# A GNN layer with edge sums by one-hot matmuls: other node tiling, output tiles finished among the groups, self term moved, count banks in pairs

## What was changed

Node tiles now hold 128 consecutive nodes, so that a tile's aggregate is complete as soon as the groups with its windows are scattered. The output is handled in 15 batches through three buffers (`o_in`): the nine batches of tiles 0 to 35, four tiles each, are finished during groups 19 to 38 (load, add of the self term and two last steps on GpSimd, ReLU, square root and scaling on ACT, statistics on DVE); tiles 36 to 48 follow at the end, mostly on DVE. The self term is computed in groups 3 to 15, two batches of two tiles in each, and its bias is added on GpSimd. The counts of ten steps go to a pair of PSUM banks, two pairs in all, and ACT copies a pair in one instruction; DVE makes one-hots for 30 steps at a time, before 20. Further: the chunks of the first two groups are stored and fetched through a small tensor of their own (`chunk_head`), x is loaded from the queue of the source indices, the adds of beta lie in groups 4 to 8, and the groups are written out, without loops.

```diff
-    FP = N // NT
+    FT = N // NP
+    RT = N - FT * NP
+    PAD = RT // 32 * 32
...
-    UPG = G // US
-    UPB = 4
-    BS = UPB * US
-    BPG = UPG // UPB
+    PS = 2 * US
+    PPG = G // PS
+    BP = 3
+    BS = BP * PS
+    BPG = PPG // BP
...
+    ROW = 2 * EC
+    FIRST = 2 * G + (-2 * G) % CI
+    FCP = FIRST // CI
...
-    last_blocks = [(t, BT) for t in range(0, NT - BT, BT)] + [((NB - 1) * BT, BT // 2), ((NB - 1) * BT + BT // 2, KB[-1] - BT // 2)]
-    LB = len(last_blocks)
-    FIRST_POOL_LN = 3
-    POOL_ADDS = (2, 3, 4)
-    DVE_OUT = (4, 5)
+    def safe_group(t):
+        return min(NG - 1, (NCH - 2 + NP // WIN * (t + 1)) // G)
+
+    out_batches = [(t, 4) for t in range(0, 40, 4)] + [(t, 2) for t in range(40, NT - 1, 2)] + [(NT - 1, 1)]
+    NOB = len(out_batches)
+    OB_GROUP = [safe_group(t + k - 1) for t, k in out_batches]
+    STREAMED = 9
+    OSLOTS = 3
+    self_batches = [(t, min(2, NT - t)) for t in range(0, NT, 2)]
+    SELF_FROM = 3
...
-    p_cnt = ps("p_cnt", [128, CB, 512])
+    p_cnt = ps("p_cnt", [128, 2, 2, 512])
+    p_turned = p_misc[:, 0:256]
+    p_out = p_misc[:, 256:512]
+    p_rows = p_main[:, :, 256:512].rearrange("p b (q d) -> p b q d", q=WIN)
...
     def node_tiles(rows, t0, k):
-        full = rows[0:FP * NT, :].rearrange("(p t) d -> p t d", t=NT)
+        full = min(k, FT - t0)
+        if full > 0:
+            pieces.append((slice(0, NP), slice(0, full), rows[t0 * NP:(t0 + full) * NP, :].rearrange("(t p) d -> p t d", p=NP)))
+        if t0 + k > FT:
...
-            store_chunks(0)
-            store_chunks(1)
+            for b in range(NB):
+                if b == NB - 1:
+                    sp.wait_ge(padded, 1)
+                for p, t, part in node_tiles(x, b * BT, KB[b]):
+                    sp.dma_start(x_f32[p, b * BT + t.start:b * BT + t.stop, :], part).then_inc(x_landed[b], 16)
...
-            for b, (t0, k) in enumerate(last_blocks):
+            def load_out(j):
+                t0, k = out_batches[j]
+                g = OB_GROUP[j]
+                sp.wait_ge(scattered[0], 16 * WIN * (g // 2 + 1))
+                sp.wait_ge(scattered[1], 16 * WIN * ((g + 1) // 2))
+                if j >= OSLOTS:
+                    sp.wait_ge(stored[slot(j)], stored_before(j))
                 for p, t, part in node_tiles(agg_rows, t0, k):
...
+            load_out(0)
+            load_out(1)
+            for j in range(NOB):
+                store_out(j)
+                if j + 2 < NOB:
+                    load_out(j + 2)
...
+            def add_bias(q):
+                t0, k = 4 * q, min(4, NT - 4 * q)
+                gp.wait_ge(self_copied, min(2 * q + 2, len(self_batches)))
+                gp.tensor_tensor(h_f32[:, t0:t0 + k, :], h_f32[:, t0:t0 + k, :], b_bc[:, :].unsqueeze(1).to_broadcast([NP, k, D]), ALU.add).then_inc(self_ready, 1)
+
+            def add_self(j):
+                t0, k = out_batches[j]
+                gp.wait_ge(agg_landed[j], landed(t0, k))
+                gp.wait_ge(self_ready, -(-(t0 + k) // 4))
+                gp.tensor_tensor(o_in[:, slot(j), 0:k, :], o_in[:, slot(j), 0:k, :], h_f32[:, t0:t0 + k, :], ALU.add).then_inc(o_ready, 1)
+
+            def scale_out(j):
+                t0, k = out_batches[j]
+                o = o_in[:, slot(j), 0:k, :]
+                gp.wait_ge(normed, j + 1)
+                gp.tensor_tensor(o, o, gamma_bc[:, :].unsqueeze(1).to_broadcast([NP, k, D]), ALU.mult).then_inc(scaled, 1)
+                gp.wait_ge(scaled, j + 1)
+                gp.tensor_tensor(o, o, x_f32[:, t0:t0 + k, :], ALU.add).then_inc(out_ready, 1)
...
+            gather(0, chunk_head, FIRST)
+            gather(1, chunk_head, FIRST)
+            make_cells(0)
+            gp.wait_ge(chunks_stored, 16)
...
+            for g in range(2, NG):
+                group(g)
+                if 0 <= g - SELF_FROM - 1 and 4 * (g - SELF_FROM - 1) < NT:
+                    add_bias(g - SELF_FROM - 1)
+                if 4 <= g < 4 + NB:
+                    add_beta(g - 4)
+                for j in range(STREAMED):
+                    if g == OB_GROUP[j] + 4:
+                        add_self(j)
+                    if g == OB_GROUP[j] + 6:
+                        scale_out(j)
...
+            def copy_ht(n):
+                t, k = self_batches[n]
+                act.wait_ge(h_turned, n + 1)
+                if n >= 2:
+                    act.wait_ge(self_mm, n - 1)
+                act.activation(h_t[:, n % 2, 0:k, :], p_turned[:, 0:k * NP].rearrange("p (t e) -> p t e", t=k), ACT.Copy).then_inc(ht_ready, 1)
+
+            def copy_self(n):
+                t, k = self_batches[n]
+                act.wait_ge(self_mm, n + 1)
+                act.activation(h_f32[:, t:t + k, :], p_out[:, 0:k * D].rearrange("p (t d) -> p t d", d=D), ACT.Copy).then_inc(self_copied, 1)
...
+            act.dma_start(head_packed, packed[0:FCP, :, :]).then_inc(head_stored, 16)
+            act.dma_start(rows_packed, packed[:, :, :]).then_inc(chunks_stored, 16)
...
-                        act.activation(slab[:, par, :, u * US * WIN:(u + 1) * US * WIN],
-                                       p_cnt[:, u % CB, 0:US * MC].rearrange("p (t c) -> p t c", t=NT), ACT.Copy).then_inc(slab_written, 1)
+                    act.activation(slab[:, par, :, u * PS * WIN:(u + 1) * PS * WIN].rearrange("p t (b c) -> p b t c", b=2),
+                                   p_cnt[:, u % 2, :, 0:US * MC].rearrange("p b (t c) -> p b t c", t=NT), ACT.Copy).then_inc(slab_written, 1)
...
+                    n = 2 * (g - SELF_FROM) + (u >= 9)
+                    if 0 <= n < len(self_batches) and u in (2, 9):
+                        copy_ht(n)
+                    if 0 <= n < len(self_batches) and u in (4, 11):
+                        copy_self(n)
+                    for j in range(STREAMED):
+                        if g == OB_GROUP[j] + 5 and u == 2:
+                            relu_o(j)
+                        if g == OB_GROUP[j] + 5 and u == 9:
+                            out_std(j)
+                        if g == OB_GROUP[j] + 6 and 2 <= u < 2 + out_batches[j][1]:
+                            out_ln(j, u - 2)
...
+                    if b == 2 or (batches == 2 and b == 1):
+                        if g >= 2:
+                            join(g - 2)
+                        for j in range(STREAMED):
+                            if g == OB_GROUP[j] + 5:
+                                out_stats(j)
...
+            def last_add(j):
+                t0, k = out_batches[j]
+                o = o_in[:, slot(j), 0:k, :]
+                v.wait_ge(agg_landed[j], landed(t0, k))
                 v.wait_ge(self_ready, -(-(t0 + k) // 4))
-                v.tensor_tensor(agg_in[:, t, :], agg_in[:, t, :], h_f32[:, t, :], ALU.add).then_inc(o_ready[b], 1)
-
-            v.wait_ge(vec_landed, 48)
-            for n in range(BATCHES):
-                if n == SUMS_AT:
-                    group(NG + 1, 1, build=False, width=LG)
-                add_bias(n)
-                if n == FIRST_ADD_AT:
-                    add_self(0)
-                if n == FIRST_LN_AT:
-                    v.wait_ge(o_relu, 1)
-                    stats_of(agg_in, *last_blocks[0])
-                if n == FIRST_LN_AT + 1:
-                    shifts_of(NB, *last_blocks[0])
-
-            def finish(b):
-
-                t0, k = last_blocks[b]
-                t = slice(t0, t0 + k)
-                v.wait_ge(normed, b + 1)
-                v.tensor_tensor(agg_in[:, t, :], agg_in[:, t, :], gamma_bc[:, :].unsqueeze(1).to_broadcast([NP, k, D]), ALU.mult).then_inc(scaled, 1)
-                if b in DVE_OUT:
-                    v.wait_ge(xb_ready, NB)
-                    v.wait_ge(scaled, b + 1)
-                    v.tensor_tensor(agg_in[:, t, :], agg_in[:, t, :], x_f32[:, t, :], ALU.add).then_inc(out_ready[b], 1)
...
+            def counts(g, u):
+                n = PPG * g + u
+                r = (BPG * g + u // BP) % RING
+                if u % BP == 0:
+                    pe.wait_ge(onehots_ready, BPG * g + u // BP + 1)
+                if n >= 2:
+                    pe.wait_ge(slab_written, n - 1)
+                for b in range(2):
+                    for s in range(US):
+                        k = u % BP * PS + b * US + s
+                        o = p_cnt[:, u % 2, b, 0:US * MC].rearrange("p (t s r) -> p t s r", s=US, r=WIN)[:, :, s, :]
+                        mm = pe.matmul(o, oh_part[:, r, k, :], oh_cell[:, r, k, :].rearrange("p (t r) -> p t r", r=WIN),
+                                       start=(s == 0), stop=(s == US - 1), skip_group_check=True)
+                mm.then_inc(counts_mm, 1)
...
+            def turn_h(n):
+                t, k = self_batches[n]
+                if n >= 1:
+                    pe.wait_ge(self_copied, n)
+                pe.wait_ge(tabs_ready, SELF_FROM + n // 2 + 1 + n % 2)
+                for j in range(k):
```

(113 more changed lines are left out.)

751 lines of the change are left out of this document (291 added, 460 removed).

## What the kernel has to compute

```python
# x: 6250 nodes x 128 (f32); 200000 edges src -> dst, sorted by dst
h = jnp.maximum(_layernorm(x, axis=-1), 0.0)
msg = jnp.einsum('ed,fd->ef', h[src], W_msg)
agg = jax.ops.segment_sum(msg, dst, num_segments=N)
deg = jax.ops.segment_sum(jnp.ones_like(dst, dtype=x.dtype), dst, num_segments=N)
agg = agg / jnp.maximum(deg, 1.0)[:, None]
out = jnp.einsum('nd,fd->nf', h, W_self) + b_self + agg
out = jax.nn.relu(out)
mu = jnp.mean(out, axis=-1, keepdims=True)
var = jnp.mean(jnp.square(out - mu), axis=-1, keepdims=True)
result = x + (out - mu) * jax.lax.rsqrt(var + 1e-5) * gamma + beta
```

## Where the time went without the edit

| | us |
|---|---|
| median of three runs | 833.14 |
| profiled execution, its own time | 831.92 |
| its span | 830.1 |
| DVE busy | 760.9 (92%) |
| PE busy | 702.9 (85%), 9261 matmuls |
| ACT busy | 650.1 (78%) |
| POOL busy | 458.6 (55%) |
| indirect store of rows (POOL L403), 80 | 1.957 each |
| chunk_rows store on the chain (SP), from 21.57 | 9.64 |
| load of a block of ten tiles from agg_rows, on the chain | 4.28 |

### Its profile

How to read it: one execution, slowest core, us unless ns; L and a number is a source line. 1 busy time by engine, 2 the same in 40 slices (tenths; PEclk the granted TensorE clock), 3 DMA queues, 4 the chain that set the end, 5 groups by cost and what they waited for, 6 DMA issues and landing times.

```text
span 830.1 us, 24812 instructions
## 1 busy us (share of the span) xinstructions
PE 702.9 (85%) x9261; PEld 648.2 (78%) x9261; DVE 760.9 (92%) x1061; ACT 650.1 (78%) x1281; POOL 458.6 (55%) x272
## 2 busy tenths in 40 slices
PE   1124989896999999999999999999999999999600
PEld 1123878786999999999999999999999999999600
DVE  6589999995999999999999999999999999982788
ACT  4385968785888888888888888888888888883274
POOL 0236576694658466655655466646665565453333
PEclk9999999998999999999999999999999999999855
DMA  8470000000000000000000000000000000000613
GB/s 206 177 233 7 7 7 9 9 2 16 9 11 11 15 9 10 13 16 10 10 12 16 12 10 10 15 16 10 10 15 16 10 10 13 13 9 14 155 32 123
DMA packets 15074, 27.16 MB, mean 33 GB/s; under 512 B 2991, under 2 KB 9997, under 8 KB 14921
## 3 DMA queue, kind: packets, MB, share of 16 engines
q1 hardware_dynamic: 9772, 15.61, 6.3%
q0 software_dynamic: 4480, 8.02, 3.5%
q10 hardware_dynamic: 796, 3.20, 1.5%
HBM read 15.59 MB, written 12.86 MB: 34 GB/s over the span
## 4 chain that ended last, share of the span: by engine, by line
PE 67%; DVE 11%; issue 7%; ACT 6%; DMA 4%; POOL 4%; SPq 0%; POOLq 0%; ACTq 0%; DVEq 0%
PE p_main L1016 40%; PE p_cnt L1006 22%; DVE oh_cell L852 3%; DVE oh_part L849 2%; DMA slab<-in_src 2%; PE p_rows L1057 2%; DVE shift L711 1%; DVE stats L688 1%; PE p_degs L1046 1%; ACT h_f L535 1%; DMA chunk_rows<-slab 1%; ACT slab L672 1%; ACT slab L611 1%; POOL codes L393 1%; POOL agg_rows L403 1%
## 5 line engine op out<-in xcount | busy, mean ns | idle before, releaser
L611 ACT ACTIVATE slab<-p_cnt 128x490 f16<-128x490 f32 x945 | 522.7, 583 | 113.8 <-PE p_cnt L1006 98.7
L1016 PE MATMUL p_main<-slab,h_lo 128*128 128x240 f16 (+1 forms) x1960 | 448.9, 264 | 0.0
L1016 PE MATMUL p_main<-slab,h_hi 128*128 128x240 f16 (+1 forms) x1960 | 448.9, 264 | 0.0
L1006 PE MATMUL p_cnt<-oh_cell,oh_part 125*128 125x98 f16 x4725 | 360.6, 210 | 38.1 <-DVE oh_cell L852 28.5
L849 DVE TENSOR_TENSOR oh_part<-iota_part,tabs 125x2560 f16<-125x2560 f16 (+1 forms) x237 | 362.7, 1530 | 0.0
L1006 PEld LDWEIGHTS p_cnt<-oh_cell,oh_part 125*128 125x128 f16 x4725 | 297.4, 99 | 59.4 <-DVE oh_cell L852 26.4
L852 DVE TENSOR_TENSOR oh_cell<-iota_cell,tabs 125x1960 f16<-125x1960 f16 (+1 forms) x237 | 286.1, 1207 | 0.0
L1016 PEld LDWEIGHTS p_main<-slab,h_lo 128*128 128x128 f16 x1960 | 189.9, 97 | 7.3
L1016 PEld LDWEIGHTS p_main<-slab,h_hi 128*128 128x128 f16 x1960 | 189.6, 97 | 7.2
L403 POOL DMA_INDIRECT agg_rows<-rows,node_col x80 | 156.5, 1957 | 67.1 <-issue 51.3
L393 POOL TENSOR_TENSOR codes<-codes,edge_rows 120x125 f16<-120x125 f16 x40 | 79.6, 1990 | 190.0 <-ACT codes L521 189.9
(11 more groups left out here) (134 smaller groups left out, 397.4 us busy)
## 6 DMA issues: line engine op xcount, KB each, us to landing
agg_rows<-zero_row SPq DMA_DIRECT2D x1, 2744.0 KB
same_win<-cont_rows SPq DMA_DIRECT2D x1, 2400.0 KB, 9.5
x_f<-in_x ACTq DMA_DIRECT2D x4, 560.0 KB, 14.4
slab<-agg_rows SPq DMA_DIRECT2D x4, 560.0 KB, 8.5
out<-slab SPq DMA_DIRECT2D x4, 560.0 KB
chunk_rows<-slab SPq DMA_DIRECT2D x2, 781.2 KB
agg_rows<-rows,node_col POOLq DMA_INDIRECT x80
h_f<-in_dst SPq DMA_DIRECT2D x1, 781.2 KB
```

Source lines behind the costliest of these rows:

```text
L611: act.activation(slab[:, par, :, u * US * WIN:(u + 1) * US * WIN], p_cnt[:, u % CB, 0:US * MC].rearrange("p (t c) -> p t c", t=NT), ACT.Co ...
L1006: mm = pe.matmul(o, oh_part[:, u // UPB % RING, k, :], oh_cell[:, u // UPB % RING, k, :].rearrange("p (t r) -> p t r", r=WIN), start=(s == ...
L1016: mm = pe.matmul(p_main[:, par, 0:cols], (h_hi, h_lo)[part][:, a, :], slab[0:NP, par, a, 0:cols], start=(m == 0), stop=(m == 2 * NT - 1))
```

## A guess before measuring

PE and DVE were taken to bind the groups together, with the gain in the tail. 833 - 40 (tail) - 6 (start) + 16 (self term) + 38 (streaming) = 841, stated as 838 us because some blocking may fall into gaps; range 812 to 858 us.

## Timing with the edit

The edit cost 6.6% of the run time.

The changed kernel took 890.84 us (median of four runs, 882.03 to 893.69), the kernel before 833.21; the ratio is 1.0662, 95% interval 1.0583 to 1.0742. It is slower by 6.6%: the forecast said 838 us, in a range of 812 to 858 us.

The account below looks back on a forecast made before the run.

Parts of the forecast that it names:

- in the groups PE and DVE bind together: In the groups: PE busy throughout and DVE idle only about 0.3 us per period of 16.82 us, so both set the pace.
- period of 16.82 us: Time between the first one-hots of two successive groups, at 722.88 and 739.70 us, in the kernel before.
- 16 for the self term: In the groups: the self term takes PE 1.33 us for four tiles, 16 us for 49, added to a full PE.
- 38 for the streaming: In the groups: output batches cost DVE 16 us of statistics and waits plus 31 of blocking, less some 9 given back.
- GpSimd's elementwise work stops DVE: In the groups: GpSimd adds or products, three per batch at about 1.15 us each, block DVE 31 us more.
- 31 of blocking: In the groups: DVE time lost to three GpSimd adds or products of 512 elements per streamed batch, 31 us.
- the statistics and what follows them: In the groups: DVE's statistics with aggregation and waits, about 1.8 us per four tiles, 16 us for nine batches.
- 1.33 for four tiles: In the groups: PE's time for the self term of four tiles, in us.
- The tail: After the last scan: about 66 us falls to an estimated 26 us with thirteen tiles left, 40 us saved.
- the start: Before the groups: a small first store of chunks replaces one of 9.64 us, counted as 6 us saved.

## Looking back

### Why the prediction was right in direction and wrong in size

**The main cause.** The kernel is slower because GpSimd's chain in a group (codes, column copy, two indirect stores, copy, gather) was stretched in every second group from 12.1 to 26.3 us, past the 16.9 us of a group, so that GpSimd came late with the next codes or with the self term's add, and PE stood still. It was stretched because its instructions get through mostly where DVE pauses or runs something short between its one-hots, and the change moved those places. What shows it is a pair of kernels that differ in nothing but DVE's order inside a group, both with one-hots of 20 steps and without any output tile finished among the groups. In the changed kernel's order groups 19 to 38 took 408.6 us and the kernel 949.4; in the order of before (scan of degrees after the fourth batch of one-hots, join and maximum after the fifth, reciprocal after the sixth) they took 334.4 us and the kernel 869.5. (These two ran on different chips, where the kernel before took 833.4 and 835.1 us.) With the output tiles finished among the groups, putting that order back took them from 433.9 to 378.8 us and the kernel from 923.4 to 869.8, both on one chip. The kernel before needs 337.3 us for these groups. Both pairs have one-hots of 20 steps; that the same holds at the 30 steps of the changed kernel is inferred from its chains, which look alike.

**The step that failed: "in the groups PE and DVE bind together".** GpSimd's chain had no term in the sum. The forecast took the groups' period of 16.82 us as given for everything not added to them, and did not ask what the new order on DVE and the longer one-hots do to GpSimd, which was 55% busy. It put 54 us more on the groups (16 for the self term, 38 for the streaming); measured were 102.1. With no streaming at all, that is, with no output tile finished among the groups, the changed kernel's groups 19 to 38 took 402.9 us, 65.6 more than before. With streaming they took 404.5. The streamed work thus added almost nothing to this; that it filled time in which the engines stood anyway is likely, but was not tested. The direction counts for little: 838 us is within 1% of 833, and what made the kernel slower was not in the sum.

**"GpSimd's elementwise work stops DVE": half of it.** I had read one direction of a two-way exclusion, a one-hot of 4.46 us in place of 1.49 beside a GpSimd add of 2.91 us. The other direction is the costlier here: GpSimd waits beside one-hots that DVE issues back to back, and one add on 128x128 elements took 13.26 us instead of 0.45. The Trainium skill, SBUF — State Buffer, section SBUF: two separate sides, states that DVE and GpSimd share a pair of ports as an exclusive lock, held for a whole instruction, and counts a DVE instruction with two SBUF inputs among those that take it against GpSimd's reads; the trace agrees that each holds up the other, but not that the wait ends with the instruction that holds the lock: GpSimd's add waited through five pairs of one-hots.

**The 38 us for the streaming: near, but of another kernel.** Where DVE had its order of before, streaming raised groups 19 to 38 from 334.4 to 378.8 us, by 44; there PE waited for DVE's one-hots, as forecast. The forecast split holds there too: DVE's one-hots, slot one-hots included, took 32.2 us more with the streaming (forecast: 31 of blocking), and the statistics and what follows them 15.4 (forecast: 16). But blocking is not in proportion to GpSimd's elements: with the three GpSimd operations cut to a quarter of them the kernel was 11 us slower.

**The 16 us for the self term: right.** In the changed kernel's groups 11 to 14, which hold self work and no late codes (PE was busy for all of 280 to 350 us), a group took 18.0 us for 16.9 before, 1.1 to 1.2 us more where the forecast had 1.33 for four tiles. Over 13 groups that is 15 us. Groups 3 to 18 grew by 34.9 us; the other 20 lie mainly in two places. Groups 16 to 18 grew by 10.7 us, and there PE waited twice for late codes. Groups 5 to 9 grew by 22.3 us with some 6 of the self term in them; there PE waited 13.8 us for DVE's one-hots and not for codes, beside GpSimd's adds of beta of up to 4.81 us, which the change moved into groups 4 to 8 and which no term of the forecast covers.

**The tail was nearly right, the start too, by some luck.** From group 39 on 34.1 us fell away; forecast were 40. With no streaming that part took 101.7 us instead of 56.6. The start to group 3 was 6.7 us shorter, forecast 6, but two other kernels with the same code ahead of group 3 were 4.7 and 5.4 us shorter still, so a match within 1 us is luck.

**A price not in the sum: the clock.** Each time PE stood about 6 us in a streaming group, its granted clock fell to 0.50 (1.2 GHz) and came back 3 to 5 us after it had work again. Group 22 took 25.1 us and its neighbour 17.0. Over 430 to 835 us the mean granted clock was 0.93, against 1.00 over 402 to 739 us in the kernel before. The wait for late codes is thus paid a second time in slow matmuls.

**What stays open.** In the kernel before, the scan of degrees after the third batch and maximum and reciprocal after the sixth cost some 9 us only (842.5 us): its chain grew to 14.0 and 15.0 us and still fitted. Which other part of the change makes the order so costly is not settled; candidates are the codes made five steps later, the transposes after 70 steps in place of 65, and the pairs of banks. Nor was it tried which of the moved instructions matters most, nor before's order with one-hots of 30 steps. Why a scan of 0.45 us lets GpSimd through in one place and not in another is open too, and so is why the kernel before has one chain of 30.8 us, in a group of 25.7, and none like it once its groups are regular.

### What to carry to other kernels

An engine with slack in total can still be the limit if its instructions wait for gaps of another: add up its chain of one period, in the slow and the fast phase, before moving anything on the engine that gates it. Treat the places of DVE's small instructions between long one-hots as part of the design, and measure with only their order put back before blaming the work that was added. When a wait vanishes and the time stays, as with ACT's wait for the add, look for the engine that stands behind both.

### What the hardware showed that was not expected

- A GpSimd instruction beside back-to-back fp16 one-hots on DVE took up to 16.23 us for an indirect store (1.00 where it runs free among the groups) and 13.26 us for an add of 128x128 (0.45 where it runs free). It is not freed by the end of one DVE instruction: a store of 10.88 us spans four batches, a reciprocal and the maximum.
- The delay depends on the phase: with GpSimd's streamed work cut to a quarter the groups alternated between 16.9 and 24 us, and the kernel was 11 us slower than with all of that work.
- The eviction of 980 elements from two banks took 990 ns, of 490 from one bank 583 ns: 15% less per element, which bought nothing that a run here shows, as ACT was 66% busy.
